# Products at the head taken by weight chunk, and the last tile's end shared between engines

**Trace summary.** The page is one execution under the profiler, slowest core; times in us unless marked ns, Lnnn a source line. Parts: engine busy times, 40 slices in busy tenths (PEclk is TensorE's granted clock), DMA queues, the critical chain, the costliest instruction groups (busy, mean ns, idle before and its releaser), DMA issues.

```text
span 737.9 us, 15752 instructions; the slowest of 8 cores (733.6 to 737.9 us)
## 1 busy us (share of the span) xinstructions
PE 608.8 (83%) x4595; PEld 329.2 (45%) x4680; DVE 555.2 (75%) x1140; ACT 538.5 (73%) x1060; POOL 208.3 (28%) x185
## 2 busy tenths in 40 slices
PE   1478878988888889899988999965998896996992
PEld 0233345445555555555555555533553342442441
DVE  4453488999989989889888888989649759759133
ACT  2125388889898889889888998865894793683773
POOL 3450212412422432442243124301013403302214
PEclk9998999999999999999999999995999999998997
DMA  6999388988878879998988878798905090331502
GB/s 155 166 190 148 83 140 149 185 151 164 175 149 150 174 153 155 183 185 150 178 169 165 141 158 171 121 251 196 298 26 204 29 309 34 111 119 57 171 17 98
DMA packets 202594, 111.21 MB, mean 151 GB/s; under 512 B 181392, under 2 KB 184592, under 8 KB 202128
## 3 DMA queue, kind: packets, MB, share of 16 engines
q1 hardware_dynamic: 197392, 95.52, 57.4%
q0 software_dynamic: 5120, 14.68, 13.3%
HBM read 62.99 MB, written 23.59 MB: 117 GB/s over the span
## 4 chain that ended last, share of the span: by engine, by line
PE 47%; DVE 14%; issue 11%; DVEq 8%; ACT 7%; DMA 6%; POOL 2%; ACTq 2%; POOLq 0%; SPq 0%
PE PS L473 20%; PE PS L492 6%; PE PS L582 6%; DMA wbig<-wqkv 5%; PE PS L611 5%; PE PS L623 4%; DVEq L742 3%; PE PS L513 3%; DVEq L722 3%; DVE sneg L672 2%; ACT Pn L831 2%; PE PS L466 2%; DVE tmpAB L650 2%; DVE tmpAB L653 2%; PE PS L638 1%
## 5 line engine op out<-in xcount | busy, mean ns | idle before, releaser
L672 DVE CUSTOM_DVE_ANT_0 sneg<-PS,mqs 128x640 f32<-128x640 f32 (+1 forms) x272 | 217.2, 814 | 54.4 <-PE PS L492 50.0
L831 ACT ACTIVATE Pn<-sneg,nm 128x640 bf16<-128x640 f32 (+1 forms) x272 | 221.0, 814 | 34.6 <-DVE nm L672 34.0
L473 PE MATMUL PS<-wbig,xll 128*128 128x512 bf16 x741 | 178.4, 381 | 10.5 <-DVE tmpAB L653 8.9
L492 PE MATMUL PS<-kT,qEO 128*128 128x128 bf16 (+3 forms) x641 | 111.7, 277 | 23.9 <-DVE nm L672 22.5
L987 POOL TENSOR_TENSOR kqnat<-tmpAB 128x512 bf16<-128x512 f32 x74 | 94.2, 1273 | 128.5 <-DVE tmpAB L653 125.4
L473 PEld LDWEIGHTS PS<-wbig,xll 128*128 128x128 bf16 x768 | 70.1, 98 | 86.2 <-issue 14.7
L492 PEld LDWEIGHTS PS<-kT,qEO 128*128 128x128 bf16 x656 | 55.0, 99 | 62.3 <-issue 29.2
L992 POOL TENSOR_SCALAR st<-st 128x1 f32<-128x1 f32 x17 | 4.6, 268 | 239.2 <-ACT st L815 239.2
L650 DVE TENSOR_TENSOR tmpAB<-PS,sb_tabs 128x512 f32<-128x512 f32 x74 | 50.8, 687 | 18.9 <-PE PS L473 18.9
L582 PE MATMUL PS<-wout_b,oTs 128*128 128x512 bf16 x253 | 61.4, 378 | 3.0 <-ACT t L922 0.8
L513 PE MATMUL PS<-v_nat,PT 128*128 128x64 bf16 x1344 | 62.2, 194 | 0.1
(11 more groups left out here) (83 smaller groups left out, 930.7 us busy)
## 6 DMA issues: line engine op xcount, KB each, us to landing
xb<-x_ext SPq DMA_DIRECT2D x20, 512.0 KB, 4.4
x2spill<-xb SPq DMA_DIRECT2D x17, 512.0 KB, 2.9
wbig<-wqkv POOLq DMA_DIRECT2D x12, 512.0 KB, 21.4
wbig<-wff SPq DMA_DIRECT2D x12, 512.0 KB, 5.0
kT<-x2spill SPq DMA_DIRECT2D x9, 512.0 KB, 6.7
out<-kT SPq DMA_DIRECT2D x9, 512.0 KB, 4.8
tmpAB<-x2spill SPq DMA_DIRECT2D x8, 512.0 KB, 7.1
v_nat<-x2spill SPq DMA_DIRECT2D x7, 512.0 KB, 8.0
```

What stands on the lines that cost most here:

```text
L473: last = pe.matmul(PSf[:, col:col + 512], xlt_part(t, c * 128, 128), wslice(base, c, lo, 512), start=(c == 0), stop=(c == 7))
L492: last = pe.matmul(PSf[:, col:col + nb * 128], qq[:, qc:qc + 128], kT[:, kc:kc + nb * 128], start=True, stop=True)
L672: ve.tensor_tensor_reduce(out=sneg[:, dst + lo:dst + 640], in0=PSf[:, col + lo:col + 640], in1=mqs[:, mcol + lo:mcol + 640], scale=-0.125, ...
L831: sc.activation(Pn[:, dst + lo:dst + 640], sneg[:, src + lo:src + 640], AF.Exp, bias=nm[:, hc:hc + 1], scale=-1.0, accum_out=rs[:, hc:hc + ...
```

**Old kernel.**

| what | value |
| --- | --- |
| measured time | 741.24 us (739.82 to 741.85) |
| profiled execution: its time, its span | 739.43 us, 737.9 us (core 6) |
| cores: spans, granted clock | 733.6 to 737.9 us, 0.964 to 0.969 |
| TensorE (PE) busy | 608.8 us, 83% |
| VectorE (DVE) busy | 555.2 us, 75% |
| ScalarE (ACT) busy | 538.5 us, 73% |
| GpSimd (POOL) busy | 208.3 us, 28% |
| chain that ended last | PE 47%, DVE 14%, issue 11%, DVEq 8%, ACT 7%, DMA 6% |

**Reference program.**

```python
def _L0_attn_ref(x, w_qkv, w_out):           # 16 heads of 64, L = 4096, D = 1024
    qkv = x @ w_qkv
    q, k, v = jnp.split(qkv, 3, axis=-1)
...
    q = q * cos + _rotate_half(q) * sin
    k = k * cos + _rotate_half(k) * sin
    scores = jnp.einsum('bhqd,bhkd->bhqk', q, k) / np.sqrt(HEAD_DIM).astype(x.dtype)
    mask = (idx[:, None] >= idx[None, :]) & (idx[:, None] - idx[None, :] < WINDOW)
    scores = jnp.where(mask[None, None], scores, jnp.finfo(scores.dtype).min)
    attn = jax.nn.softmax(scores, axis=-1)
...
def _reference_tuple_inner(x, W_r, W_k, W_v, mu_r, mu_k):
    x_prev = jnp.concatenate([jnp.zeros((B, 1, C), x.dtype), x[:, :-1, :]], axis=1)
    xr = mu_r * x + (1.0 - mu_r) * x_prev
    xk = mu_k * x + (1.0 - mu_k) * x_prev
    r = jax.nn.sigmoid(jnp.einsum('btc,dc->btd', xr, W_r))
    k = jnp.einsum('btc,dc->btd', xk, W_k)
    k_act = jnp.square(jax.nn.relu(k))
    out = r * jnp.einsum('btc,dc->btd', k_act, W_v)
...
x = x + _layernorm(_L0_attn_ref(_layernorm(x), w_qkv, w_out))
x = x + _layernorm(_L0_ffn_ref(_layernorm(x), W_r, W_k, W_v, mu_r, mu_k))
```

**Modification.** Each chunk of the key, query and value weights has a semaphore of its own. The keys of tiles 0, 1 and 2 are computed with six banks open: for each chunk that has landed, the two matmuls of that chunk in each of the six products. The same is done for tile 3's queries (two banks) and tile 0's values (banks 4 and 5). Tile 4's inputs, keys and queries get slots ahead of the value products; loads of inputs are issued earlier by six slots, and some further slots move. Tile 1's rotated keys go into the buffer of the queries, so that two tiles' keys can be open. In the last group of rows VectorE takes columns 0 to 639 (scale, shift and addition), ScalarE and GpSimd the remaining 384, and the store is in two parts.

```diff
-MM_SLOT = {"x": -2, "k0": 1, "k1": 2, "q0": 3, "kt": 5, "q1": 6, "v0": 8, "qt": 9, "v1": 10, "ot": 40,
+MM_SLOT = {"x": -2, "k0": 1, "k1": 2, "q0": 3, "kt": 5, "q1": 6, "v0": 8, "qt": 9, "v1": 11, "ot": 40,
            "w0": 44, "w1": 47}
-STEP_SLOT = {"xload": -13, "tabload": -24, "stats1": -8, "rstd1": -7, "norm1": -6, "stats2a": 46,
-             "stats2b": 48, "rstd2": 48, "nb2": 48, "apply2": 52, "add2": 52, "spill": 54}
+STEP_SLOT = {"xload": -19, "tabload": -25, "stats1": -8, "rstd1": -7, "norm1": -6, "stats2a": 46,
+             "stats2b": 48, "rstd2": 48, "nb2": 48, "apply2": 51, "add2": 52, "spill": 54}
 HEAD_SLOT = {
-    0: {"xload": -30, "tabload": -30, "stats1": -16, "rstd1": -14, "norm1": -11, "x": -10,
-        "k0": 29, "k1": 34, "kt": 38, "v0": 58, "v1": 60},
-    1: {"xload": -29, "tabload": -18, "stats1": -12, "rstd1": -12, "norm1": -10, "x": -4,
-        "k0": 36, "k1": 38, "kt": 39, "v0": 62, "v1": 63},
-    2: {"xload": -26, "tabload": -20, "stats1": -6, "rstd1": -4, "norm1": -4, "x": -2,
-        "k0": 39, "k1": 40, "kt": 45, "v0": 64, "v1": 66},
-    3: {"xload": -24, "tabload": -21, "stats1": -4, "rstd1": -3, "norm1": -2, "x": 3,
-        "k0": 43, "k1": 46, "kt": 49, "q0": 48, "q1": 53, "qt": 55, "v0": 68, "v1": 69},
+    0: {"xload": -30, "tabload": -27, "stats1": -14, "rstd1": -11, "norm1": -11, "x": -9,
+        "kt": 33, "v0": 64, "v1": 64},
+    1: {"xload": -29, "tabload": -18, "stats1": -13, "rstd1": -9, "norm1": -9, "x": -5,
+        "kt": 34, "v0": 65, "v1": 65},
+    2: {"xload": -24, "tabload": -25, "stats1": -10, "rstd1": -8, "norm1": -3, "x": -3,
+        "kt": 36, "v0": 66, "v1": 66},
+    3: {"xload": -22, "tabload": -22, "stats1": -8, "rstd1": -5, "norm1": 1, "x": 3,
+        "k0": 31, "k1": 32, "kt": 40, "qt": 44, "v0": 67, "v1": 68},
+    4: {"xload": -16, "tabload": 36, "stats1": 30, "rstd1": 30, "norm1": 33, "x": 38,
+        "k0": 41, "k1": 42, "kt": 56, "q0": 45, "q1": 46, "qt": 58},
 }
+
+
+KG = 28
+QG = 37
+V0_SLOT = {"0": 59, "1": 60, "2": 62, "3": 64}
...
-EARLY_SLOT = {"stats3": 54, "rstd3": 56, "norm3": 57, "tx": 60}
-MASK_OFF = -1
+EARLY_SLOT = {"stats3": 54, "rstd3": 56, "norm3": 58, "tx": 60}
+MASK_OFF = 0
 PREP = 23
 ITEM_STEP = 2
-ITEM_SLOT = {"ld": -5, "stats3": -1, "rstd3": -1, "norm3": 1, "tx": 3}
+ITEM_SLOT = {"ld": -6, "stats3": -1, "rstd3": -1, "norm3": 1, "tx": 3}
 MIX0 = 315
 MIX0_STEP = 1
 MIX_LEAD = 10
-OUT_LAG = {"ff": 2, "rstd4": 2, "nb4": 3, "t2": 3, "ob": 3, "store": 12, "res": -2}
-WF_SLOT = {"wfk": 303, "wfr": 310, "wfv": 320}
+OUT_LAG = {"ff": 2, "rstd4": 2, "nb4": 2, "t2": 3, "ob": 3, "store": 7, "res": 0}
+WF_SLOT = {"wfk": 303, "wfr": 310, "wfv": 321}
 WF_STEP = 6
 
-CAST0 = 78
+CAST0 = 79
 CAST_STEP = 8
 FULL_SLOT = 332
-HEAD_END = 45
+
+SPLIT = 640
+HEAD_END = 59
...
+        if t < 3:
+            steps.update({"k0": KG + t, "k1": KG + t})
+        elif t == 3:
+            steps.update({"q0": QG, "q1": QG})
+        if t == 0:
+            steps.update({"v0": V0_SLOT["3"], "v1": V0_SLOT["3"]})
...
+                if kind == "vc":
+                    if t == 0:
+                        for bank in (4, 5):
+                            open_uses[bank] = uses.get(bank, 0)
+                            uses[bank] = HEAD_USES[bank] = uses.get(bank, 0) + 1
+                    continue
+                if t == 0 and kind in ("v0", "v1"):
+                    bank = 4 if kind == "v0" else 5
+                    table[(kind, t)] = (len(table), bank, open_uses[bank])
+                    continue
                 if n < HEAD_END:
-                    bank = (6, 7, 0, 1, 2, 3, 4, 5)[count % 8]
+                    bank = (6, 7, 0, 1, 2, 3, 4, 5)[count % (6 if open_uses else 8)]
                     HEAD_USES[bank] = uses.get(bank, 0) + 1
...
                         if t == 4:
-                            sync.wait_ge(S["wk"], 64)
+                            sync.wait_ge(S["wk3"], 16)
                         sync.dma_start(out=x_tile(t), in_=d_x[t * 128:(t + 1) * 128, :]).then_inc(xsem(t), 16)
                     if n == 44:
...
+                        if g == 15:
+                            sync.wait_ge(S["obv"], 1)
+                            sync.dma_start(out=d_out[g * 128:(g + 1) * 128, 0:SPLIT],
+                                           in_=res_tile(g)[:, 0:SPLIT]).then_inc(S["store3"], 16)
+                        lo = SPLIT if g == 15 else 0
                         sync.wait_ge(S["ob"], g + 1)
-                        sync.dma_start(out=d_out[g * 128:(g + 1) * 128, :], in_=res_tile(g)).then_inc(
+                        sync.dma_start(out=d_out[g * 128:(g + 1) * 128, lo:1024], in_=res_tile(g)[:, lo:1024]).then_inc(
                             S["store%d" % (g % 6)], 16)
...
+            def partial(pe, kind, t, base, lo, cc):
+
+                col = mm_col(kind, t)
+                for c in (2 * cc, 2 * cc + 1):
+                    last = pe.matmul(PSf[:, col:col + 512], xlt_part(t, c * 128, 128),
+                                     wslice(base, c, lo, 512), start=(c == 0), stop=(c == 7))
+                if cc == 3:
+                    last.then_inc(S["mm"], 1)
+
+            def head_keys(pe):
+                for cc in range(4):
+                    pe.wait_ge(S["wk%d" % cc], 16)
+                    for t in range(3):
+                        if cc == 0:
+                            wait_bank(pe, "k0", t)
+                            wait_bank(pe, "k1", t)
+                            pe.wait_ge(empty_sem("x", t), empty_cnt("x", t))
+                        partial(pe, "k0", t, 1, 0, cc)
+                        partial(pe, "k1", t, 1, 512, cc)
+                    if cc == 1:
+                        inputs(pe, 3)
+
+            def head_queries(pe):
+                for cc in range(4):
+                    pe.wait_ge(S["wq%d" % cc], 16)
+                    if cc == 0:
+                        wait_bank(pe, "q0", QT0)
+                        wait_bank(pe, "q1", QT0)
+                    partial(pe, "q0", QT0, 0, 0, cc)
+                    partial(pe, "q1", QT0, 0, 512, cc)
+
+            def head_values(pe, cc):
+                pe.wait_ge(S["wv%d" % cc], 16)
+                if cc == 0:
+                    wait_bank(pe, "v0", 0)
+                    wait_bank(pe, "v1", 0)
+                partial(pe, "v0", 0, 2, 0, cc)
+                partial(pe, "v1", 0, 2, 512, cc)
...
+                    g = tile_at(n, "nb4")
+                    if g == 15:
+                        ve.wait_ge(S["rstd4"], g + 1)
+                        ve.scalar_tensor_tensor(stat2(st4, g, 15, 1), stat2(st4, g, 12, 1), -1.0, stat2(st4, g, 14, 1),
+                                                ALU.mult, ALU.mult).then_inc(S["nbv"], 1)
+                        left = ffb[:, (g % 2) * 1024:(g % 2) * 1024 + SPLIT]
+                        ve.tensor_scalar(left, left, stat2(st4, g, 12, 1), stat2(st4, g, 14, 1),
+                                         ALU.subtract, ALU.mult)
+                        ve.wait_ge(S["res3"], 16 * (g // 6 + 1))
+                        ve.drain()
+                        ve.tensor_tensor(res_tile(g)[:, 0:SPLIT], res_tile(g)[:, 0:SPLIT], left,
+                                         ALU.add).then_inc(S["obv"], 1)
...
-                        fo = (g % 2) * 1024
-                        sc.wait_ge(S["nb4"], g + 1)
-                        sc.activation(ffb[:, fo:fo + 1024], ffb[:, fo:fo + 1024], AF.Identity,
+                        fo = (g % 2) * 1024 + (SPLIT if g == 15 else 0)
+                        end = (g % 2) * 1024 + 1024
+                        if g == 15:
+                            sc.wait_ge(S["nbv"], 1)
+                        else:
+                            sc.wait_ge(S["nb4"], g + 1)
+                        sc.activation(ffb[:, fo:end], ffb[:, fo:end], AF.Identity,
                                       bias=stat2(st4, g, 15, 1), scale=stat2(st4, g, 14, 1)).then_inc(S["t2"], 1)
...
-            def weight_load(gp, dst, src, sem):
+            def weight_load(gp, dst, src, sem, chunks=True):
                 for c in range(4):
-                    gp.dma_start(out=dst[:, 2 * c:2 * c + 2, :], in_=src[:, 2 * c:2 * c + 2, :]).then_inc(S[sem], 16)
+                    gp.dma_start(out=dst[:, 2 * c:2 * c + 2, :], in_=src[:, 2 * c:2 * c + 2, :]).then_inc(
+                        S[sem + str(c) if chunks else sem], 16)
...
-                            dst = knat if i < 2 else qnat
+                            dst = knat if i < 2 and t != 1 else qnat
                             gp.wait_ge(empty_sem(kind, t), empty_cnt(kind, t))
-                            if i == 0 and t > 0:
-                                gp.wait_ge(S["mm"], mm_no("kt", t - 1))
-                            if i == 2 and t > QT0:
-                                gp.wait_ge(S["mm"], mm_no("qt", t - 1))
+                            if i == 0 and t > 1:
```

(81 more changed lines are left out.)

1 line of the change is left out of this document (added), and 2 rows, old and new, of the table SEMS.

**Outcome.** New time over old: 0.9854, so faster.

The kernel after takes 730.06 us (median of 4 runs), against 740.94 for the kernel before beside it: a ratio of 0.9854, 95% interval 0.9836 to 0.9873, that is 10.8 us less. The prediction was 727 us with a range of 722 to 734; the time lies inside, 3 us above the forecast, and the gain is three quarters of the 14 us forecast. The intervals leave out those executions in which one half of the chip ran at a lower clock.

The account below looks back on a forecast made before the run. The head was taken as bound by waits for transfers, then by TensorE, with full transfer queues setting tile 5's transposes after the change. 741.2 - 12.5 (head) - 2 (end) = about 727 us, range 722 to 734.

Parts of the forecast that it names:

- The mechanism: At the head: tile 4's projections and transposes (about 8 us of TensorE) move ahead of the last value chunk, into TensorE's idle time.
- three quarters of tile 0's value products: At the head: about 2.6 us of TensorE work moves ahead of the last value chunk, into idle time.
- What the value products wait for: Last value chunk at about 60.5 us; behind it about 1 us of tile 0 and six products, 11 us with scores.
- The bound by full queues: Transfers between 58.90 us and tile 5's transposes cost 28 us of full queues; compressed, they end near 88 to 90.
- which the following tiles carry on unchanged: After the head: the 12.5 us gained at tile 5's transposes stay whole through the following tiles.
- The base of 100.7 us for tile 5: Start of tile 5's transposes before the change, from which the forecast moved them to 88 us.
- 12.5 us of gain: At the head: tile 5's transposes at 88 us, not 100.7, the largest term of the sum.
- The split of the last group: At the end: the last tile's 1.24 us on ScalarE and 2.34 on GpSimd, split by columns, give about 2 us less.
- The way to the other side: Early heads wait through transposing transfers and TensorE's falling clock, and the reordered head worsens the steady tiles: about 744 us; slower 0.03.

**Why the prediction was right, and what it missed.**

**The mechanism was right, as far as it went.** The forecast was that moving tile 4's key and query products, and part of tile 0's value products, ahead of the last value chunk would fill time in which TensorE idles, and bring tile 5's input transposes to about 88 us. They came at 84.9 to 87.2 us on the eight cores (84.6 to 88.5 when traced again). The main cause of the 10.8 us is this: ahead of 59.4 us TensorE now does 34.6 us of work, and before 28.4 (core 0), so that behind the landing of the value weights only the value products are left, and TensorE idles there for 2.6 us up to tile 5 where it idled for 6.1. With tile 4's work put back behind the value products, all else as in the kernel after, the kernel took 739.73 us (8.4 us more), and tile 5 began 8.3 us later on core 0.

**The prediction gave the chunks too little.** It counted chunks only as three quarters of tile 0's value products (2.6 us), and said nothing of the keys and queries. With each product waiting for its whole weights again, and tile 4 still early, the kernel took 737.5 us, 6.8 us more than after: on core 0 the keys of tiles 0 to 2 end 7 us later, then the queries, then tile 4's chain of 13 us, and the first value product moves from 59.4 to 65.5 us. So taking weights by chunk is what makes the room that tile 4's work is put in. That run undid the chunks of keys, queries and values at once; the 7 us stand already at the end of the keys. Apart from the end each part alone is worth little (the kernels with one part undone are 4.0 and 2.4 us below before, about 1 of it from the end), together some 10 us. And the value chunks, which the sum did count, hardly matter in the kernel after, by its traces: the last of them lands at 57.2 to 59.7 us by core, and the last quarter of tile 0's products runs near 63 to 65 on all. That the time at tile 5 came out near the forecast, though the keys and queries by chunk were not in the sum, is in part luck.

**What the value products wait for was mis-stated.** The forecast put the last chunk at 60.5 and let the products before it go as their chunks came, with 11 us of work behind it and the last value product of tile 3 ending near 74. The chunk lands a little earlier than that (start of its issue plus the longest time to landing: 58.9 us in the median of the cores, 57.9 before), but the first value product starts at 59.0 to 60.5, as it stands behind tile 4's chain of rotations and transposes, and all eight products of tiles 0 to 3 come behind it: the last one ended at 77.5 on the slowest core, 75.7 on core 0.

**The bound by full queues came out close.** Between 59 us and tile 5's transposes the forecast took 28 us of full DMA work and an end at 88 to 90. From 58.9 to 90 us the DMA share rose from 0.63 to 0.96 (slowest cores of the two traces), and tile 5 began at 87.2 us on that core after, at 85.3 in the median. On core 0 both candidates are nearly full from 59.4 us to tile 5: TensorE is busy for 23.4 of 26.0 us, and the DMA share is 1.00. No run here takes the transfers away, so that the DMA queues set this time is not shown; the forecast may be right for a bound that did not bind.

**The step that failed: "which the following tiles carry on unchanged".** The gain was 11.9 us at tile 5, 10.3 at tile 19, 8.8 at the first feed-forward product and 6.4 at the first product of the second super-group, which are groups 4 to 7 of the 16 groups of rows (medians of the cores). A move by one slot that the prediction had passed over causes most of the loss: the output scaling goes one slot earlier on ScalarE, and GpSimd's additions (2.4 to 2.5 us) then lie on VectorE's mixing operations, which they stretch from 0.75 to 2.68 us and from 0.17 to 1.96. With that one slot put back, tile 19 to the second super-group took 108.6 us where the kernel after takes 112.3. Some of it is made up later: from tile 19 to the end the slot costs 2.0 us by the traces (275.9 and 273.9), and about 1 us by the times (731.26 and 733.17 us, ratios to before 0.9843 and 0.9856), within the intervals. The 1.6 us lost between tiles 5 and 19 are left open. They fall on some cores only (core 0 keeps its pace, core 1 loses 2 us between tiles 12 and 19), with DMA shares up to 1.00 there and up to 10.2 us from issue to landing for a transpose (8.8 on core 0), but no run isolates it, and in the second trace of the kernel after it was 0.5 us.

**Two smaller sizes.** The base of 100.7 us for tile 5 was that of the slowest core, which is also the latest of eight there (median 97.2). It lies 4.5 us behind core 0, as it began the value products 1.8 us later (59.48 and 57.67), took 1 us more for the first two of them at a lower clock (5.66 and 4.71), and needed 3.43 us at a granted clock of 0.53 for a later one that takes 1.89. So 12.5 us of gain (100.7 less 88 is 12.7) was set against the wrong base, though the median gain, 11.9 or 9.8, is near it. The split of the last group was put at 2 us: the stretch behind the last variance shrank from 10.1 to 8.5 us, and alone it is worth 1.1 us (ratio 0.9985, interval 0.9968 to 1.0001).

**The way to the other side did not come.** The forecast had one way to end slower, at 744 us: early heads made to wait by the transposing transfers and by TensorE's clock. The times of the kernel after that the ratios compare are 729.4 to 733.6 us. The part of the clock is seen, and small: on core 1 the first value product ran at a granted clock of 0.59 and took 3.06 us where core 0 has 1.89, and cores 1 and 2, the two with 0.95 from 58.9 to 90 us, reach tile 5 last, at 87.2 and 86.8 us, against 84.9 to 86.4.

**What to carry to other kernels.**

Where an engine idles ahead of a landing, look for both halves of the remedy: work that can be moved into the idle time, and a way to have its inputs ready in it. Each half alone gave 1 to 3 us here and the two together about 10, so undoing one of them makes the other look useless.

In a schedule of slots, a move of one slot on one engine changes what overlaps on two others. Compare the durations, not only the order, of the same operations before and after: three more stretched ones among 99 cost VectorE 4 us net. And compare them within one trace: four others, stretched in the kernel before too, cost 8 us and are seen in no such difference.

A gain at the head is worth following point by point and on all cores before it is counted at the end, and in a second execution: 11.9 us at tile 5 were 9.8 in the next.

**What the runs showed of the hardware.**

A GpSimd addition of 128x1024 fp32 (2.35 us) stretched VectorE's bf16 operations on SBUF (0.75 to 2.68 us) and a tiny copy (0.17 to 1.96), and left alone the row maxima that read PSUM and one mask from SBUF (0.82 us under it as without it). In the kernel after the three stretched pieces are the same to 0.02 us on all eight cores, and again in its second trace, so such a loss is no noise, though it hides well in a total. Four more such pieces (2.67 to 2.84 us) are in every kernel traced, the kernel before included.
